# Key copies behind the rotation, two low parts on VectorE, and turned rows handed over by halves, in a decoder layer on eight cores

## The edit

Four things are edited. The low parts of pieces 13 (the last gate piece, 1024 wide) and 15 (the second piece of context value weights, 512 wide) are made by VectorE and no longer by Pool. Pool's copy of the first half of the odd keys, which stood between its second and third cosine product, stands behind all four, next to the copy of the second half. Pool's clearing of `q_z` moves behind its roots for the group norm. In the feed-forward part the four turned blocks of a tile's rows go by two into two PSUM banks, each with a signal of its own, and ScalarE waits for each half by itself; and TensorE's product for the last hidden block of the second tile is split in two, with the first turned block of hidden rows between the halves.

```diff
--- before.py
+++ after.py
@@ -59,7 +59,7 @@
 Q_ORDER = (0, 1, 2, 3, 4, 5, 6, 7, 11, 12, 8, 13, 14, 9, 10, 15)
 Q_ON_POOL = (0, 1, 2, 3, 4, 5, 11, 12, 6, 7, 13, 14, 8, 9, 10, 15)
 assert sorted(Q_ON_POOL) == sorted(Q_ORDER)
-LO_ON_POOL = (13, 15)
+LO_ON_POOL = ()
 PT_SLOTS, PROB_SLOTS = 4, 3
 SPLIT = [n for n, p in enumerate(PIECES) if p[0] not in ("wk", "wq", "wo")]
 
@@ -261,6 +261,7 @@
         H_BANK = ((2, 3, 4, 5), (0, 1, 6, 7))
         HT_BANK = ((2, 3, 4, 2), (0, 1, 6, 0))
         FY_BANK = (5, 7)
+        XT_BANK = ((0, 6), (0, 7))
         HR_ON = (("dve", "pool", "pool", "dve"), ("dve", "act", "pool", "dve"))
         HQ_ON = (("dve", "dve", "act", "act"), ("dve", "act", "dve", "act"))
         R_BANK, Z_BANK = (7, 0), (7, 1)
@@ -530,13 +531,11 @@
 
             def odd_keys(rows, n):
                 pool.wait_ge(k_lo_done, 2 * KC)
-                pool.wait_ge(qk_cos_done, 2 * n + 2)
+                pool.wait_ge(qk_cos_done, 4)
                 pool.tensor_copy(k_o[rows, :, :], raw(k_e[DK:2 * DK, :, :])).then_inc(k_turn, 1)
                 pool.wait_ge(k_turn, n + 1)
 
             for u in range(4):
-                if u == 2:
-                    odd_keys(slice(0, DK), 0)
                 pool.wait_ge(tab_in[u // 2], 16)
                 pool.wait_ge(qk_raw_done, u + 1)
                 if u >= 2:
@@ -544,13 +543,13 @@
                 table = tab[:, 2 * (u // 2), 2 * (u % 2):2 * (u % 2) + 2, :].rearrange("p c t -> p (c t)")
                 pool.tensor_tensor(qk_cos[:, u % 2, :], qk_raw[:, u % 2, :], table, ALU.mult).then_inc(qk_cos_done, 1)
             pool.wait_ge(qk_rot, 4)
-            pool.memset(raw(q_z[:, :, :, :]), 0.0)
-            w_split_lo(13)
-            pool.wait_ge(w_lo_pool, 1)
+
+
+            odd_keys(slice(0, DK), 0)
             odd_keys(slice(DK, 2 * DK), 1)
             pool.tensor_copy(k_e[DK:2 * DK, :, :], raw(k_e[0:DK, :, :])).then_inc(k_dup, 1)
             pool.wait_ge(k_dup, 1)
-            w_split_lo(15)
+
             for g in range(2):
                 pool.wait_ge(gn_var, 8 * g + 8)
                 pool.sem_inc(held_pool, 1)
@@ -558,6 +557,7 @@
                 pool.wait_ge(root_in, g + 2)
                 pool.tensor_tensor(gn_rs[:, g], gn_ve[:, g], mhalf[:TT, 0:8].rearrange("p (t h) -> p t h", t=2), ALU.pow).then_inc(gn_rstd, 1)
 
+            pool.memset(raw(q_z[:, :, :, :]), 0.0)
             for t in range(NT):
                 pool.wait_ge(b_var, t + 1)
                 pool.sem_inc(held_pool, 1)
@@ -764,10 +764,10 @@
             table(ACT.Gelu)
 
             def x_quant(t, halves=(0, 1)):
-                act.wait_ge(f_xt_full, t + 1)
                 for half in halves:
                     part = slice(half * KC // 2, (half + 1) * KC // 2)
-                    act.activation(xq_t[:, part, t * TT:(t + 1) * TT], P[:, 6 + t, 0:KC * TT].rearrange("p (c n) -> p c n", c=KC)[:, part, :], ACT.Identity, bias=magic[:, 1:2]).then_inc(f_xt, 1)
+                    act.wait_ge(f_xt_full, 2 * t + half + 1)
+                    act.activation(xq_t[:, part, t * TT:(t + 1) * TT], P[:, XT_BANK[t][half], 0:KC * TT].rearrange("p (c n) -> p c n", c=KC)[:, part, :], ACT.Identity, bias=magic[:, 1:2]).then_inc(f_xt, 1)
 
             def r_column(t):
                 act.wait_ge(rr_zero, 3)
@@ -933,11 +933,12 @@
             in_order((w, 3), (k_split, 6), (w, 4), (k_split, 7), (w, 5), (w, 6))
             in_order((rot_step, 0), (w, 7), (rot_step, 1), (w, 8), (w, 9), (rot_step, 2), (w, 10), (w, 11), (rot_step, 3), (rot_step, 4))
             w_split_lo(12)
+            w_split_lo(13)
             dve.wait_ge(d_in, 16)
             in_order((s_decay, 0), (s_decay, 1), (s_decay, 2), (s_decay, 3), (s_decay, 4), (s_decay, 5),
                      (head_stats, 0), (head_stats, 1), (head_stats, 2), (head_stats, 3))
             head_vars(0)
-            in_order((w, 14), (s_decay, 6), (s_decay, 7), (w, 16))
+            in_order((w, 14), (s_decay, 6), (s_decay, 7), (w, 15), (w, 16))
             in_order((normalise, 0), (head_stats, 4), (head_stats, 5), (head_stats, 6), (head_stats, 7), (head_vars, 1), (w, 17), (g_gate, 0), (g_gate, 1),
                      (g_split, 0), (g_split, 1), (normalise, 1), (w, 18), (g_gate, 2), (g_gate, 3), (w, 19), (g_split, 2), (g_split, 3))
 
@@ -1460,8 +1461,9 @@
             def turned_x(t):
                 pe.wait_ge((f_xr_act, f_xr_dve)[t], 1)
                 for c in range(KC):
-                    m = pe.transpose(P[:, 6 + t, c * TT:(c + 1) * TT], cr[:, t, c * 128:(c + 1) * 128], idn[:TT, :TT])
-                m.then_inc(f_xt_full, 1)
+                    m = pe.transpose(P[:, XT_BANK[t][c // 2], c * TT:(c + 1) * TT], cr[:, t, c * 128:(c + 1) * 128], idn[:TT, :TT])
+                    if c % 2 == 1:
+                        m.then_inc(f_xt_full, 1)
 
             def turned_r(t):
                 pe.wait_ge(f_rx, t + 1)
@@ -1512,8 +1514,9 @@
             hidden(0, NH - 1, range(KC // 2, KC))
             for n in range(NH - 1):
                 hidden(1, n)
+            hidden(1, NH - 1, range(KC // 2))
             turned_h(0, 0)
-            hidden(1, NH - 1)
+            hidden(1, NH - 1, range(KC // 2, KC))
             turned_h(0, 1)
             down(0, 0)
             turned_h(0, 2)
```

## The program it belongs to

```python
x = x + retention(layernorm(x))             # 8 heads, q and k 64 wide, v 128 wide
x = x + cross_attention(layernorm(x), ctx)  # 8 heads of 64, context width 384
x = x + ffn(layernorm(x))                   # 512 -> 2048 -> 512, quantised

# retention
q, k, v = split(h @ w_qkv.T); q, k = xpos(q), xpos(k)      # rotation by position
out = (q @ k.T * scale * decay_mask) @ v
y = silu(h @ w_gated.T) * groupnorm(out) @ w_proj.T

# cross attention
y = softmax((x @ Wq) @ (ctx @ Wk).T / 8) @ (ctx @ Wv) @ Wo + bo

# ffn, for each of the two linear layers
xq = clip(round(x * 127 / max|x| per row), -128, 127)
wq = clip(round(w / mean|w|), -1, 1)
y = (xq @ wq.T) * scales + b
```

## Where the time went without the edit

| | us |
|---|---|
| time, median of 3 runs | 168.28 (168.09 to 168.44) |
| profiled execution: its own time | 168.62 |
| its span on the slowest core (core 5) | 166.8 |
| spans of the 8 cores | 164.5 to 166.8 |
| TensorE busy | 159.7 (96%) |
| ScalarE busy | 113.9 (68%) |
| VectorE busy | 113.2 (68%) |
| Pool busy | 72.5 (43%) |
| share of TensorE in the chain that ended last | 73% |

### Profiler output for the unedited kernel

One profiled execution on the slowest core, in us unless ns is written; L12 is line 12 of the kernel. 1 busy time (PEld: TensorE's weight loads), 2 busy tenths in 40 slices (PEclk: granted clock), 3 DMA queues, 4 the chain that ended last, 5 costly groups with the idle time before them and its releaser, 6 DMA issues.

```text
span 166.8 us, 3087 instructions; the slowest of 8 cores (164.5 to 166.8 us)
## 1 busy us (share of the span) xinstructions
PE 159.7 (96%) x1114; PEld 131.2 (79%) x1114; DVE 113.2 (68%) x240; ACT 113.9 (68%) x203; POOL 72.5 (43%) x78
## 2 busy tenths in 40 slices
PE   7898999998999999999999999999999999899991
PEld 7897999975899998877779987888886675566660
DVE  0378993999962599878271669766883591889931
ACT  5356674393447748799945695779959779888630
POOL 2832600973469942600011659998105107127500
PEclk9999999999999999999999999999999999999999
DMA  5899999899999999994799947998996000400002
GB/s 93 211 266 322 340 318 304 289 282 227 313 282 300 338 295 346 331 330 120 200 280 176 359 164 211 224 320 213 239 241 244 0 4 0 126 0 0 4 20 90
DMA packets 11711, 35.12 MB, mean 211 GB/s; under 512 B 1848, under 2 KB 3520, under 8 KB 11584
## 3 DMA queue, kind: packets, MB, share of 16 engines
q1 hardware_dynamic: 11664, 34.93, 71.1%
q10 hardware_dynamic: 32, 0.00, 0.0%
HBM read 34.43 MB, written 0.47 MB: 209 GB/s over the span
## 4 chain that ended last, share of the span: by engine, by line
PE 73%; DVE 2%; issue 1%; ACT 0%
PE psum L72 8%; PE psum L74 8%; PE psum L73 8%; PE psum L1390 7%; PE psum L1377 7%; PE psum L1356 4%; PE psum L1479 4%; PE psum L1334 4%; PE psum L1417 4%; PE psum L1500 4%; PE psum L1360 3%; PE psum L1245 2%; PE psum L1493 2%; PE psum L1235 2%; DVE w_lo L834 1%; PE psum L1485 1%
## 5 line engine op out<-in xcount | busy, mean ns | idle before, releaser
L834 DVE TENSOR_TENSOR w_lo<-w_raw,w_hi 128x1024 fp32r<-128x1024 f32 x16 | 22.1, 1393 | 2.7 <-ACT w_hi L640 2.7
L640 ACT ACTIVATE w_hi<-w_raw 128x1024 fp32r<-128x1024 f32 (+1 forms) x18 | 18.4, 1037 | 6.8 <-DMA w_raw<-in_w_split 6.8
L970 DVE TENSOR_REDUCE small<-psum 112x1 f32<-112x750 f32 x16 | 14.9, 937 | 7.7 <-PE psum L1360 7.7
L736 ACT ACTIVATE prob<-psum,small 112x750 f32<-112x750 f32 x16 | 14.2, 885 | 6.5 <-DVE small L970 5.3
L72 PE MATMUL psum<-xt_hi,w_hi 128*128 128x224 f32 x64 | 17.8, 279 | 0.0
L73 PE MATMUL psum<-xt_lo,w_hi 128*128 128x224 f32 x64 | 17.6, 275 | 0.0
L74 PE MATMUL psum<-xt_hi,w_lo 128*128 128x224 f32 x64 | 17.5, 274 | 0.0
L573 POOL TENSOR_SCALAR f_raw<-f_raw,wq_inv 128x1024 f32<-128x1024 f32 x12 | 13.3, 1119 | 9.0 <-DVE o_f L1004 5.2
L691 ACT ACTIVATE f_raw<-f_raw 128x1024 f32<-128x1024 f32 x16 | 16.7, 1047 | 0.0
L695 ACT ACTIVATE w_q<-f_raw,magic 128x1024 bf16<-128x1024 f32 x12 | 13.6, 1144 | 0.0
L1377 PE MATMUL psum<-idn,prob 112*125 112x112 f32 x96 | 13.2, 273 | 0.1
(11 more groups left out here) (186 smaller groups left out, 425.6 us busy)
## 6 DMA issues: line engine op xcount, KB each, us to landing
f_raw<-in_w_ffn SPq DMA_DIRECT2D x28, 512.0 KB, 7.8
w_raw<-in_w_split SPq DMA_DIRECT2D x19, 512.0 KB, 8.4
w_raw<-in_w_ffn SPq DMA_DIRECT2D x4, 512.0 KB, 9.6
tab<-in_xpos SPq DMA_DIRECT2D x2, 896.0 KB, 12.2
dmat<-pw_scr SPq DMA_DIRECT2D x1, 1127.0 KB, 9.3
wq_f<-in_w_split SPq DMA_DIRECT2D x2, 512.0 KB, 9.8
w_raw<-in_w_split SPq DMA_DIRECT2D x6, 128.0 KB, 5.1
ctx_raw<-in_ctx_t SPq DMA_DIRECT2D x3, 188.0 KB, 5.1
```

Source lines behind the costliest of these rows:

```text
L640: act.activation(flat(w_hi, n), flat(w_raw, n), ACT.Copy).then_inc(w_hi_done, 1)
L736: act.activation(prob[:, u % PROB_SLOTS, :], score_row(u), ACT.Exp, bias=negmax[:, t, h:h + 1], accum_out=rsum[:, t, h:h + 1]).then_inc(ex ...
L834: dve.tensor_tensor(flat(w_lo, n), flat(w_raw, n), raw(flat(w_hi, n)), ALU.subtract).then_inc(w_lo_dve, 1)
L970: dve.tensor_reduce(negmax[:, t, h:h + 1], score_row(u), AX.X, ALU.max, negate=True).then_inc(max_done, 1)
```

## Expected

TensorE, busy for 96% of the span, was taken as the bound, so only short holes on the last core could be won: 0.5 + 0.2 = 0.7 us, giving 167.6 us, range 167.0 to 168.4.

## On the chip

The edit cost 1.2% of the run time.

| | before | after |
|---|---|---|
| time, median (us) | 168.19 (167.99 to 168.44, 4 runs) | 170.14 (170.03 to 171.15, 4 runs) |
| ratio to before | | 1.0122, 95% interval 1.0096 to 1.0147 |
| profiled execution: span, slowest core (us) | 166.8 (core 5) | 168.3 (core 1) |
| TensorE busy (us) | 159.7 | 159.2 |
| VectorE busy (us) | 113.2 | 117.2 |

The kernel became 1.2% slower, by 1.95 us. TensorE has as much work as before; the time is in holes of it. VectorE's busy time rose by 4.0 us, although two low parts of usual length are 1.2 and 0.6 us.

A forecast was written before the change was run, and what follows sets the result against it.

The forecast's parts named there:

- the two low parts given to VectorE: Low parts of pieces 13 and 15, moved from Pool: claimed paid mostly from VectorE's idle time, with nothing in the sum.
- the half-size low part: Ahead of the normalisation, which ends at 65.33 against TensorE's load at 65.94: strongest way to a loss, 0.6 us.
- copies beside VectorE's other low parts: Loss case: slack ahead of the normalisation used up and these low parts stretched another 1 us, giving about 168.8 us.
- The value stage: Value products: moving Pool's first odd-key copy behind the rotation removes TensorE's 0.37 us wait; at most 0.6, taken 0.5 us.
- The feed-forward part: Second half of the tokens: ScalarE rounds turned blocks by halves, starting about 0.2 us earlier, with VectorE's maxima following.
- The first tile's earlier start: Feed-forward, first half of the tokens: same signalling by halves fills holes that the later VectorE wait takes back, zero gain.
- The split product: Feed-forward, last hidden product split: fills holes that the later wait for VectorE takes back, zero gain.

## Afterwards

### Why the prediction was wrong

The kernel went from 168.19 to 170.14 us, by a ratio of 1.0122. The forecast had been 167.6 us, 0.7 less, and slower had been given one chance in ten.

**The main cause.** VectorE's low parts of the last two gate pieces (12, which it always made, and 13, which the change gave it; each a subtraction of two SBUF tensors, 128 x 1024) now meet Pool's three key copies: they take 3.58 and 3.70 us on the slowest core instead of 1.22. TensorE therefore waits 1.21 us for the first of them, and 1.20 us for the decay products behind the second. These two waits are 2.4 us of the 2.5 us that this core spends over the undisturbed length of the stage (38.11 against 35.57 us). With the copies held back until the first decay product is done, and nothing else changed, both low parts take 1.23 us and both waits are gone, on all 8 cores, and the ratio falls from 1.0122 to 1.0024 (0.9994 to 1.0055).

**It takes both halves of the change.** With only the low parts moved, the first of the two fell beside Pool's clearing of a buffer and took 1.22 us, and only the second met a copy (up to 3.47 us). With only the first copy moved, only the first low part met a copy (up to 3.04 us), and the decay products waited for TensorE and not for VectorE, since Pool made the other. In both, the stage from the first query product to the group norm was 35.56 to 35.69 us on all cores. Together, two stretched low parts stand in a row ahead of the decay products, 7.20 us for what takes 2.5 us alone, and the stage reached 38.16 us.

**Not every core loses 2.4 us.** On the two cores that do, the first low part began 0.19 and 0.40 us behind the start of the second copy, so the pair stood behind that copy and the doubling. On the other six it began beside the first copy, and TensorE waited 0.6 us at most in that place; on two of them, with low parts of 1.76 and 3.07 us and of 2.14 and 3.71 us, it did not wait. So the slack took up one stretched low part on every core, and two on these two cores only. As the time is that of the last core, the worst meeting sets it. The late start alone costs nothing: with the copies held back one core began the first low part later still, after 3.39 us of idle time, without a wait.

**The step that failed.** The prediction said that the two low parts given to VectorE "are paid mostly from its idle time" and put nothing for them into its sum. It held the half-size low part for the strongest way to a loss, and added that copies beside VectorE's other low parts might stretch these by another 1 us, to about 168.8 us. (Its terms do not give that figure: 167.6 and 1 us are 168.6, and with the 0.6 us of the half-size one 169.2.) The mechanism was named, but its size was far off and came from no row: the pair of low parts on the slowest core is stretched by 7.20 - 2.46 = 4.7 us, and 2.4 us of that reach TensorE. The kernel before could have said so: there one sine product beside a copy took 2.40 us, and such a product takes 0.63 us otherwise, so one meeting already cost 1.8 us. A copy lasts 2.7 us, three follow each other, and a low part that starts at the head of one comes out about 1.1 us after that copy's end. In the kernel before, the later two copies ran beside decay products, which read PSUM and were not slowed (0.39 us beside a copy as well as without one), and the clearing ran beside the low part. The change put the copies beside the low parts.

**The value stage, taken as a gain of 0.5 us.** The mechanism was right: with the copy out of the rotation the sine product takes 0.63 us instead of 2.40, and no core waits for a low part. The size was wrong. Only one core of eight had had that wait, and moving the first copy alone gave a ratio of 1.0008 (0.9981 to 1.0035). The last core of one profiled execution was read as the last core of all of them. In the repeated runs of the kernel before, the last core changes from one execution to the next. Nor does the gain show once the loss is taken away: with the copies held back the ratio is 1.0024 (0.9994 to 1.0055), and the forecast 167.6 us would be 0.996.

**The feed-forward part, taken as a gain of 0.2 us.** Right in kind and nearly in size: from the second tile's statistics to the end it was 21.82 to 21.84 us and is 21.68 to 21.70, 0.15 us less on every core. The first tile's earlier start gave nothing, as forecast: the stage up to the second tile's statistics is 58.93 to 58.96 us before and 58.93 to 58.95 after. The split product lies in the stage that gained, and its share was not separated.

**The half-size low part ahead of the normalisation, feared at 0.6 us.** It costs nothing: the stage from the first group-norm statistics to those of `x1` is 25.17 to 25.22 us before and 25.18 to 25.21 after.

**What stays open.** The low parts alone came out at 1.0053 (1.0015 to 1.0091) and the feed-forward edits alone at 1.0044 (1.0004 to 1.0084), while their traces show no new wait that would pay for it. In the profiled executions the first query product starts between 20.0 and 23.2 us, depending on the core and the execution, and this scatter goes straight into the time of the last core. Whether it accounts for these two ratios is open. With the low parts alone, a wait in the gate stage in executions without a trace is not excluded either.

### What to carry to other kernels

Before work is moved on Pool or VectorE, write down for each stage what stands beside it on the other one and where its operands lie: here a VectorE subtraction of two SBUF tensors (1.22 us) took 3.58 us when it began just behind a Pool copy, beside a clearing 1.22 us, and a product with an operand in PSUM was not slowed. Cost such a pair by what is left of the neighbour plus its own length, not by a percentage, with the start that suits worst, and count how many stand in a row ahead of the next thing TensorE needs. And where eight cores are timed by the last one, look at the same wait on all of them before counting it as a gain.

### What the runs showed of the hardware

VectorE and Pool took turns in such meetings. In the changed kernel on core 1 the second copy ends at 49.67 (46.97 + 2.70), and the low part beside it, begun at 47.16, ends at 50.74, 1.07 us after the copy. The doubling copy, begun at 49.73, ends at 53.29, and the next low part ends at 54.36, again 1.07 us after it. That is about the length of a whole low part (1.22 us) behind each copy, not a sharing of pace; and the doubling, which began while the first low part was still going, took 3.56 us instead of 2.69, 0.87 longer. With the low parts alone moved, one core had the order turned round: a low part that began at 46.79 took its 1.23 us, and the copy begun at 47.03 took 3.55 us.

That the product with a PSUM operand is free of this shows in 0.39 us beside a copy.

This agrees with the Trainium skill, page "SBUF — State Buffer", section "Who interferes with whom": a VectorE instruction with two SBUF inputs contends with a Pool instruction that reads SBUF, and not with one that only writes it; the one that comes second is blocked for the whole of the other. The runs bear out the parts that they touch: 3.58 us beside a copy, 1.22 us beside the clearing.
